# Three graph layers: the half of the edge tiles with fewer destinations through a dense matrix of 7 column chunks instead of 13, the other half gathered

**Trace summary.** One profiled execution on the slowest core, in us unless ns is written; L12 is line 12 of the kernel. 1 busy time (PEld: TensorE's weight loads), 2 busy tenths in 40 slices (PEclk: granted clock), 3 DMA queues, 4 the chain that ended last, 5 costly groups with the idle time before them and its releaser, 6 DMA issues. The chain is left out here.

```text
span 5345.2 us, 57754 instructions
## 1 busy us (share of the span) xinstructions
PE 3871.6 (72%) x17006; PEld 2627.4 (49%) x17006; DVE 2374.6 (44%) x8260; ACT 1139.1 (21%) x2513; POOL 2613.5 (49%) x2753
## 2 busy tenths in 40 slices
PE   5883666666666655555362889999889899889996
PEld 4662555555555544444330544444544445445453
DVE  4552444444544433433264354334454335454336
ACT  1222444544444433333211100000000000000001
POOL 0004344344443455445533466665566665666663
PEclk9996777776777666666575999999999999999998
DMA  7994445444454322112001566767677677767774
GB/s 170 380 396 152 181 156 182 145 172 166 148 188 147 106 61 59 56 52 63 22 25 55 204 252 260 273 254 273 254 261 266 254 268 265 265 252 267 269 268 153
DMA packets 265570, 1020.69 MB, mean 191 GB/s; under 512 B 66086, under 2 KB 114373, under 8 KB 227632
## 3 DMA queue, kind: packets, MB, share of 16 engines
q1 hardware_dynamic: 132060, 716.86, 35.7%
q0 software_dynamic: 102352, 248.59, 14.4%
q10 hardware_dynamic: 30852, 51.55, 2.8%
HBM read 797.16 MB, written 219.61 MB: 190 GB/s over the span
## 5 line engine op out<-in xcount | busy, mean ns | idle before, releaser
L557 POOL DMA_INDIRECT stage<-h_tab,earr x1536 | 1454.3, 947 | 879.9 <-issue 425.1
L1021 PE MATMUL bank<-arena,xr 128*128 128x512 f32 (+1 forms) x3822 | 1748.3, 600 | 57.6 <-issue 54.6
L528 POOL DMA_INDIRECT arena<-kv_tab,idxr x832 | 808.5, 972 | 1161.1 <-DVE arena L1307 889.4
L1021 PEld LDWEIGHTS bank<-arena,xr 128*128 128x128 f32 x3822 | 707.8, 194 | 808.3 <-issue 808.0
L1540 DVE TENSOR_TENSOR sums<-sums,bank 128x128 f32 x1536 | 437.2, 285 | 907.2 <-remote 706.4
L881 PE MATMUL bank<-oh,stage 128*128 128x128 f32 x1664 | 408.7, 371 | 341.2 <-issue 337.2
L1511 DVE TENSOR_SCALAR oh<-iota_j,earr 128x128 f32<-128x128 f32 x1536 | 557.6, 370 | 96.8 <-DVE sums L1531 29.8
L998 PEld LDWEIGHTS bank<-oh,stage 128*128 128x128 f32 x3072 | 398.2, 193 | 333.1 <-issue 332.2
L881 PEld LDWEIGHTS bank<-oh,stage 128*128 128x128 f32 x1664 | 338.4, 272 | 423.7 <-issue 422.1
L884 PE MATMUL bank<-oh,arena 128*128 128x128 f32 x1664 | 380.3, 367 | 196.2 <-issue 189.0
L646 ACT ACTIVATE arena<-arena,iota_p 128x512 f32<-128x512 bf16 x416 | 276.2, 712 | 1137.8 <-remote 1049.0
(11 more groups left out here) (217 smaller groups left out, 2887.6 us busy)
## 6 DMA issues: line engine op xcount, KB each, us to landing
arena<-a_tab SPq DMA_DIRECT2D x273, 1792.0 KB
a_tab<-stage SPq DMA_DIRECT2D x70, 1792.0 KB
a_tab<-sums POOLq DMA_DIRECT2D x21, 1792.0 KB, 13.4
kv_tab<-stage SPq DMA_DIRECT2D x48, 768.0 KB
arena<-rel_d SPq DMA_DIRECT2D x52, 512.0 KB
stage<-h_tab,earr POOLq DMA_INDIRECT x1536
arena<-key_d ACTq DMA_DIRECT2D x40, 512.0 KB, 10.7
arena<-in_edge_weight ACTq DMA_DIRECT2D x40, 512.0 KB, 13.4
```

Source lines behind the costliest of these rows:

```text
L528: G.indirect_dma_start(kv[b % 3][:, t, :], None, kv_tab, bass.IndirectOffsetOnAxis(idxr[:, b % 3, t:t + 1], 0))\
L557: G.indirect_dma_start(gring[:, (q % NG) * GRP + s, :], None, h_tab[l], bass.IndirectOffsetOnAxis(src_i[:, t:t + 1], 0)).then_inc(row_land ...
L1021: mm = M.matmul(o_[:, 0:cw], xr[:, n, :], abuf[B % NBUF][:, n % KB, 0:cw], start=n == 0, stop=n == NT - 1)
```

**Old kernel.**

| what | before |
|---|---|
| time, median of 3 runs | 5381.48 us |
| these runs, one by one | 5386.73, 5381.48, 5376.69 us |
| the profiled execution's span | 5345.2 us |
| PE busy | 3871.6 us (72%) |
| PE weight loads | 2627.4 us (49%) |
| DVE busy | 2374.6 us (44%) |
| ACT busy | 1139.1 us (21%) |
| POOL busy | 2613.5 us (49%) |
| moved by DMA | 1020.69 MB, 191 GB/s |
| graph layers begin (first row products) | 2968.9, 3748.6, 4525.3 us |

**Computes.**

```python
def layer0(x, src, dst, ntype, etype, ...):   # attention over the edges, N 6250, H 8, D 16, T 4, R 6
    k, q, v = (typed_linear(x, W, ntype).reshape(N, H, D) for W in (Wk, Wq, Wv))
    a = (typed_rel(k[src], rel_att, etype) * q[dst]).sum(-1) * rel_pri.T[etype] / sqrt(D)
    ex = exp(a - segment_max(a, dst)[dst])
    attn = ex / maximum(segment_sum(ex, dst)[dst], 1e-09)
    h = segment_sum(typed_rel(v[src], rel_msg, etype) * attn[:, :, None], dst).reshape(N, 128)
    h = typed_linear(h, Wa, ntype)
    h = h * gate + x * (1 - gate)
    return layernorm(x + h)
def gcn_conv(x, W, b, src, dst, ew):
    h = x @ W
    deg = segment_sum(ew, dst)
    dinv = where(deg > 0, rsqrt(deg), 0)
    return segment_sum(h[src] * (dinv[src] * ew * dinv[dst])[:, None], dst) + b
def layer1(x, src, dst, ew, ...):          # three graph layers; self loops of weight 1 are appended
    for W, b, g, be in three sets:
        x = batch_norm(gcn_conv(x, W, b, src, dst, ew), g, be)   # relu after the first two
    return x
# 106250 edges, sorted by dst; x: (6250, 128) f32
x = layernorm(x + layer0(x, ...))
x = layernorm(x + layer1(x, ...))
```

**Change tried.** A half of the tiles (416) goes through the dense matrix. At run time the kernel reads the first destination of tile 416: if it lies over 3125, the second half is taken, otherwise the first. The matrix has 3136 destination columns, from 0 or from 3125 on, and 416 own columns: 7 chunks. The other 416 tiles are gathered. POOL no longer clears parts of A; SP clears all of it during the attention, two blocks in a batch. 144 of the 416 scatters stand between the attention's gathers, from batch 28 on, 48 behind them and 224 behind POOL's addition. A node's own row is no longer added to each chunk through the identity matrix: 13 products with the layer's weights make them, and DVE writes them, multiplied, into the accumulator, in place of clearing it. The factors of all chunks and their statistics come after the last window. The core of the diff:

```diff
-T1 = 320
+T1 = 416
 KB = 7
 NBUF = 4
 LEAD = 24
 TAIL = 6
 QSTEP = 9
 KT = 8
-KR = 3
-SB = 36
-SPB = 9
+KR = 4
+SB = 28
+SPB = 6
 SY = 48
-ZC = 3
+ZPB = 2
...
-    WA = NP_ + T1
+    HALF = N // 2
+    WD = -(-(HALF + 1) // 64) * 64
+    WA = WD + T1
+    ND = -(-WA // 512)
     BPC = NT // KB
-    DCH = [NCH - 1] + list(range(NCH - 1))
+    DCH = [ND - 1] + list(range(ND - 1))
     dcols = lambda c: min(512, WA - 512 * c)
-    NBLK = NCH * BPC
-    zero_of = [BPC * c + k for c in DCH for k in range(BPC)]
-    zeros_by = lambda b: min(NBLK, BPC * ZC + (3 * b if b < 3 else 2 * b + 3))
+    NBLK = ND * BPC
+    zeros_by = lambda b: min(NBLK, ZPB * b)
...
-            for z in range(BPC * ZC):
-                if z:
-                    pool.wait_ge(kv_copied, z * NT // (BPC * ZC))
-                G.dma_start(a_flat[zero_of[z], :, :], hd[:, 0:KB * 512]).then_inc(a_zeroed[z // BPC], 16)
-                if z % BPC == 3 and z > 2 * BPC:
-                    j = z // BPC - 1
-                    if j == 1:
-                        pool.wait_ge(a_zeroed[0], 16 * BPC)
-                        pool.wait_ge(cell_ready, 1)
-                    pool.wait_ge(a_zeroed[j], 16 * BPC)
-                    pool.wait_ge(tot_added, 4 * j)
-                    for t in range(4 * (j - 1), 4 * j):
-                        scatter(t)
...
+            slots, first_of = {}, 0
             for b in range(SB, NB):
-                for k in range(SPB if b > SB else 4):
-                    slots.setdefault((b, k % NG if b > SB else 2 + k % 2), []).append((first_of, NCH - 1))
+                for k in range(SPB):
+                    slots.setdefault((b, k % NG), []).append(first_of)
                     first_of += 1
...
+                if b == SB:
                     pool.wait_ge(tot_ready, 1)
+                    for j in range(ND):
+                        pool.wait_ge(a_zeroed[j], 16 * BPC)
...
-                if l:
-                    for c, (c0, cw) in enumerate(CH):
-                        pool.wait_ge(rows_done, NCH * l + c + 1)
-                        G.memset(acc[:, c0:c0 + cw], 0.0).then_inc(acc_set, 1)
                 pool.wait_ge(rows_saved, 16 * NCH * (l + 1))
 
                 if l == 0:
                     if Q >= NG:
                         pool.wait_ge(sum_done, Q - NG + 1)
                     for s in range(GRP):
-                        t = T1 + q * GRP + s
+                        t = q * GRP + s
...
-                for k, rows in enumerate((key_d, ew)):
-                    act.dma_start(kew[:, c % KR, k, :], rows[c * KT * P:(c + 1) * KT * P].rearrange("(a e) -> a e", a=1)
+                for k, rows in enumerate((key_d, ew_d)):
+                    act.dma_start(kew[c % KR][:, k, :], rows[bass.ds(half_act * (T1 * P) + c * KT * P, KT * P)].rearrange("(a e) -> a e", a=1)
                                   .to_broadcast([P, KT * P])).then_inc(kew_in[c % KR], 16)
...
-                    o_, cw = bank[4 + (NCH * l + k) % 4], dcols(c)
+                    o_, cw = bank[4 + (ND * l + k) % 4], dcols(c)
                     B = NBLK * l + (NT * k + n) // KB
-                    if n == 0 and NCH * l + k >= 4:
-                        pe.wait_ge(dense_added, NCH * l + k - 3)
+                    if n == 0 and k < 4:
+                        pe.wait_ge(acc_set, NCH * (l + 1))
+                    if n == 0 and k >= 4:
+                        pe.wait_ge(dense_added, ND * l + k - 3)
                     if n == 0 and k == 4:
                         pe.wait_ge(aux_ready, l + 1)
                     if n % KB == 0:
                         pe.wait_ge(a_in[B % NBUF], 16 * (B // NBUF + 1))
-                    if n == NT - 1:
-                        for m in range(c * 4, min(NT, c * 4 + 4)):
-                            M.matmul(o_[:, (m - 4 * c) * P:(m - 4 * c + 1) * P], xr[:, m, :], ident[:, :],
-                                     start=False, stop=False)
                     mm = M.matmul(o_[:, 0:cw], xr[:, n, :], abuf[B % NBUF][:, n % KB, 0:cw], start=n == 0, stop=n == NT - 1)
...
+                if l:
+                    pe.wait_ge(dense_added, ND * l)
+                    pe.wait_ge(aux_ready, l)
+                for c, (c0, cw) in enumerate(CH):
+                    if c >= 4:
+                        pe.wait_ge(acc_set, NCH * l + c - 3)
+                    M.matmul(bank[4 + c % 4][:, 0:cw], wg[:, l, :], fm[:, c0:c0 + cw], start=True, stop=True).then_inc(own_done, 1)
                 q = 0
-                for k in range(NCH):
+                for k in range(ND):
...
+            def choose_half():
+
+                dve.wait_ge(edges_in, 16 * len(loads))
+                dl.link(V.tensor_copy(mid[:, 0:1], base_row[0:1, T1:T1 + 1]))
+                dl.link(V.tensor_scalar(mid[:, 1:2], mid[:, 0:1], HALF + 0.5, None, ALU.is_gt))
+                dl.inc(V.tensor_scalar(mid[:, 2:3], mid[:, 1:2], float(HALF), None, ALU.mult))
+                V.tensor_copy(half[:, :], mid[:, 1:2]).then_inc(half_ready, 1)
+                dve.wait_ge(half_ready, 1)
+
+            def cell_bases():
+
+                at = load_half(mybir.EngineType.DVE) * T1
+                V.tensor_scalar(scr[0:1, 3, :], base_row[0:1, bass.ds(at, T1)], mid[:, 2:3], None, ALU.subtract).then_inc(base_set, 1)
...
+            half_ = load_half(mybir.EngineType.DVE)
+            other = GT - half_ * GT
+            dl.inc(V.tensor_copy(rel_g, rel_c[:, bass.ds(other, GT)]))
+            V.tensor_copy(src_i, src_c[:, bass.ds(other, GT)]).then_inc(src_ready, 1)
+            dl.inc(V.tensor_copy(base_row[32:33, 0:GT], base_row[0:1, bass.ds(other, GT)]))
+            dl.inc(V.tensor_copy(base_row[32:33, GT:ET], base_row[0:1, bass.ds(half_ * T1, T1)]))
+            dve.wait_ge(src_ready, 1)
+            dl.link(V.tensor_copy(ew_g, ew_c[:, bass.ds(other, GT)]))
...
                     V.tensor_tensor(xr[:, n0:n1, :], bank[c % 4][:, 0:cw].rearrange("p (t f) -> p t f", f=D),
                                     nodec[:, n0:n1, H:H + 1].to_broadcast([P, n1 - n0, D]), ALU.mult).then_inc(hrow_ready, 1)
-                    if l == 0:
-                        V.memset(acc[:, c0:c0 + cw], 0.0).then_inc(acc_set, 1)
+                for c, (c0, cw) in enumerate(CH):
+                    dve.wait_ge(own_done, NCH * l + c + 1)
+                    V.tensor_tensor(acc[:, c0:c0 + cw], bank[4 + c % 4][:, 0:cw], big[:, c0:c0 + cw], ALU.mult).then_inc(acc_set, 1)
                 dve.wait_ge(acc_set, NCH * (l + 1))
+                first = load_half(mybir.EngineType.DVE) * HALF
...
-                    w = min(512, NP_ - 512 * c)
+                    w = min(512, WD - 512 * c)
                     dve.wait_ge(a_used, NBLK * l + BPC * (k + 1))
-                    a_ = acc[:, 512 * c:512 * c + w]
-                    V.tensor_tensor(a_, a_, bank[4 + (NCH * l + k) % 4][:, 0:w], ALU.add).then_inc(dense_added, 1)
-                    dve.wait_ge(dense_added, NCH * l + k + 1)
+                    a_ = acc[:, bass.ds(first + 512 * c, w)]
+                    V.tensor_tensor(a_, a_, bank[4 + (ND * l + k) % 4][:, 0:w], ALU.add).then_inc(dense_added, 1)
+                    dve.wait_ge(dense_added, ND * l + k + 1)
...
-                def finish(c):
-
-                    c0, cw = CH[c]
-                    dl.link(V.tensor_tensor(acc[:, c0:c0 + cw], acc[:, c0:c0 + cw], big[:, c0:c0 + cw], ALU.mult))
-                    dl.link(V.bn_stats(bst[:, c, :], acc[:, c0:min(c0 + cw, N)]))
...
-                    while left and final_after[left[0]] <= q and DCH.index(left[0]) < k:
-                        assert a == T1
-                        dve.wait_ge(win_added, GT * l + (q + 1) * GRP)
-                        finish(left.pop(0))
                 assert a == T1
-                while k < NCH:
+                while k < ND:
                     add_dense(k, GT)
                     k += 1
                 dve.wait_ge(win_added, GT * (l + 1))
 
 
-                for c in left:
-                    finish(c)
+                for c in range(NCH + 1):
+                    if c < NCH:
+                        c0, cw = CH[c]
+                        dl.inc(V.tensor_tensor(acc[:, c0:c0 + cw], acc[:, c0:c0 + cw], big[:, c0:c0 + cw], ALU.mult))
+                    if c:
+                        c0, cw = CH[c - 1]
+                        dl.wait(2 if 1 < c < NCH else 1)
+                        dl.inc(V.bn_stats(bst[:, c - 1, :], acc[:, c0:min(c0 + cw, N)]))
+                dl.wait()
```

More of the change, by code:

```diff
@@ L110, in gnn @@
     key_d = nc.dram_tensor("key_d", (EG * P * P,), F32, kind="Internal").ap()
+    ew_d = nc.dram_tensor("ew_d", (EG * P * P,), F32, kind="Internal").ap()
     negf_d = nc.dram_tensor("negf_d", (EG * P, P), F32, kind="Internal").ap()
@@ L213, in gnn @@
         o += 2 * 4 * P
-        scr = big[:, o:o + 5 * T1].rearrange("p (k t) -> p k t", k=5)
+        scr = big[:, o:o + 4 * T1].rearrange("p (k t) -> p k t", k=4)
         key = scr[:, 0, :]
```

(71 more changed lines are left out.)

93 lines of the change are left out of this document (42 added, 51 removed).

**After the run.** Faster: a run takes 5.6% less time than it did.

| what | before | after |
|---|---|---|
| time, median | 5379.08 us (4 runs) | 5079.77 us (4 runs, 5077.01 to 5081.29) |
| ratio of times | | 0.9442, 95% interval 0.9428 to 0.9455 |
| the profiled execution: its span | 5345.2 us | 5077.5 us, own time 5079.37 us |
| PE busy | 3871.6 us (72%) | 3117.6 us (61%) |
| DVE busy | 2374.6 us (44%) | 2306.8 us (45%) |

The change takes 299 us off. PE lost 754 us of busy time. The span of the profiled execution of before is 34 us under the median of its runs, so the two spans differ by 268 us only.

A forecast was written before the change was run, and what follows sets the result against it. PE was taken to bound the layers before, POOL's gathers, held up by DVE, after: 5381 - 432 (three layers) + 65 (scatters ahead of them) - 50 (first stages) = 4964 us. Predicted: 4965 us, between 4850 and 5110.

The forecast's parts named there:

- That PE (TensorE) was the bound in the layers before: Graph layers, 777 us each: PE's 13 chunks of 49 products bound them; six chunks fewer remove 253 us of PE work per layer.
- The sum: Layer after the change: 568 us of groups, some 45 us before, about 20 us behind: 633 us, 144 less; three save 432.
- That the gathers would reach the 1.25 us at which POOL issues them, with DVE's single-column additions on top: Graph layers: 416 gathers need 520 us at POOL's pace; DVE's additions in 52 of 104 groups raise this to 568 us.
- the 5.0 us of a group without columns: Graph layers: a group of four tiles without single-column additions fits into POOL's 5.0 us; 52 of 104 groups are such.
- a group with columns: Graph layers: a group of four tiles with two rounds of single-column additions takes DVE 5.93 us; 52 of 104 groups.
- That the scatters behind POOL's addition delay the layers only because these wait for the last one (+65 us): Ahead of the layers: 224 scatters, not 89, end 170 us later, about 85 us of it slack: +65 us, at most +85.
- That the first stages would take 50 us less: First stages: 21 clears leave POOL's queue against 24 more broadcasts, and about 40 fewer scatters fall among attention's gathers: 50 us less.

**Why the prediction was right, and where it was wrong.**

The time of 5079.77 us lies inside the predicted 4850 to 5110 us and the sign was right, but two steps failed, and a third came near in size with the wrong parts. The misses in size all made the gain smaller: the time is 115 us over the forecast of 4965 us and 30 us inside the range.

**That PE (TensorE) was the bound in the layers before.** This step failed. It was read from PE's busy time, 91% of a layer, and from POOL's stops, which looked like waiting for PE. With seven of thirteen chunks of the dense matrix loaded and multiplied, and the 512 gathered tiles kept, the kernel took 5379.52 us, ratio 0.9996 to before: 46% of the dense products gone, nothing gained. The sum came near all the same because it did not use this step: it counted the layer of after from gathers and DVE, not from PE. The layers go at the pace of their gathers: 1.443 us each before, and 1.462 us after. The whole gain of the layers is that of 96 gathers fewer in each of three: 96 x 1.44 = 138 us, less 8 us for the slightly slower pace (416 x 0.019) and some 10 us for multiplications and statistics that now stand behind the last window, makes 120 us, as measured (777 to 656 us). That there are fewer gathers is the main cause of the 299 us. This is worked out from the pace: fewer gathers with all 13 chunks kept were not run. There PE would have been in the way: it was busy for 713 us of the layer before, and 96 sums less, at 424.1 / 1536 = 0.28 us each, leave an estimated 686 us, more than the 656 us that the layer takes now.

**That the gathers would reach the 1.25 us at which POOL issues them, with DVE's single-column additions on top.** The sum gave 633 us a layer, the trace 655 us. The size is near, the composition is wrong. The term that was mis-sized is the 5.0 us of a group without columns, which took 5.78 us; a group with columns took about 6.0 us, where 5.93 us was forecast. Without the 416 column additions the kernel took 5067.2 us, 13 us less and not 144. With 2/7 of the bytes loaded it took 5082.67 us; with products a quarter as wide 5055.59 us; with 2 of 7 products 5047.86 us; with a ring of five groups instead of four 5073.91 us. In all of these the gathers came 1.445 to 1.46 us apart. POOL starts them every 1.25 us and then stops until it sees a sum done, with a lead of 8, 16 or 20 gathers; in 16 gathers that is 3.4 us.

**That the scatters behind POOL's addition delay the layers only because these wait for the last one (+65 us).** This step failed by its mechanism. The stretch from the attention to the layers grew by 143 us (257 to 400 us), and not because something waited for the last scatter: that was issued at 3008 us, 61 us before the first rows. Without the 224 scatters the kernel took 4840.55 us, 239 us less, and the stretch 160 us. Put as a price, that is (400 - 160) / 224 = 1.07 us for each scatter there; in the kernel before it was (257 - 160) / 89 = 1.09 us. The change moved 135 more of them into this stretch. While POOL issues, DVE and ACT start many of their instructions only 1.40 us, or half of that, after the one before, in place of 0.27 to 0.39 us; with gathers in place of the scatters it is the same (5075.69 us).

The Trainium skill, in SBUF — State Buffer, section Who interferes with whom, has DVE and GpSimd (POOL) exclude each other on a port pair that they share, and gives ACT ports of its own. In this case's trace ACT is slowed just as DVE is (0.39 to 1.40 us from one normalization to the next), so that lock cannot be the whole of it.

**That the first stages would take 50 us less.** This held: the trace has 43 us less (2712 to 2669 us at the attention's last window), 17 us of it by the first gather of the attention (422.8 to 406.1 us).

The errors add up and do not cancel: the layers gained 368 us instead of 432 us, the stretch ahead of them lost 143 us instead of 65 us, and the first stages brought 43 us instead of 50 us. By the spans that is 268 us, where 417 us were forecast, and by the runs 299 us.

Two things stay open. The first is what makes a gather cost 1.45 us in a layer and not 1.25 us. It does not follow the dense products, the loads, the columns or the lead; the sums on PE and the eight DVE instructions of a group (four weights, four additions) went with its gathers in every kernel and were never varied alone. The second is by what path POOL's indirect DMAs slow the other engines. The trace of the kernel after suggests that the two are one. In the second half of a layer a sum that PE ends at 4220.1 us is taken up by DVE and by POOL only at 4230.2 us, 3.4 us after POOL's last issue, and this comes back with each stop of POOL. Then POOL's own issuing would hold back the sum for which POOL stops. No run shows it: POOL's indirect DMAs would have had to be spread out or replaced.

**What to carry to other kernels.**

An engine at 91% in a stage is not shown to be its bound: compute the pace of the stage's repeated unit (here 1.44 us from gather to gather) and ask which count it follows; dropping 46% of the products without touching the gathers, one run, would have shown it before the change was written. Indirect DMAs of POOL have a price for the engines beside them, about 1.07 us each where a chain of short instructions runs on DVE and ACT; put them where the other engines have slack, or make them fewer. Here 224 scatters stand beside such a chain, and they cost 239 us, against the 299 us that the change gained. And a sum's row on PE does not tell when another engine sees it: compare its end with the start of the instruction that waits for it.

**What the runs showed of the hardware.**

- While POOL issued indirect DMAs back to back at 1.26 us, DVE started dependent additions of 128x128 often 1.40 us apart and not 0.27 us (14 us and not 2.45 us for a pair of node tiles), and ACT independent activations every 1.40 us and not every 0.39 us. Gathers of 512-byte rows and scatters of 4-byte elements did the same.
- DVE's slowdown began some 12 us after POOL began to issue (2718 us; the additions are 0.26 us apart until 2730.8 us), and lasted until about 20 us after the last scatter (3008 us; DVE at full pace from 3029 us), in the kernel before about 10 us after it. ACT, idle until 2935 us, still ran 25 activations in 9.72 us before it slowed.
- In the second half of layer 2 a sum that PE ended at 4220.1 us, 13 us into a run of 16 issues of POOL, was taken up by DVE at 4230.17 us, after POOL's last issue at 4226.8 us; one that ended 9 us into the run was taken up after 1.5 us.
- 128-row gathers in a loop with sums behind them came 1.44 to 1.48 us apart in all eleven kernels (with a lead of 8, counted behind the first wait of a layer), with PE busy from 50% to 92% of the stretch, though each was issued in 0.94 us with 0.30 us between. The Trainium skill, in Perfetto Trace Analysis, section Per-engine timelines, says to time GpSimd's instructions by the spacing of their starts and not by their reported duration; here the duration is 0.95 us, the spacing back to back 1.25 us, and the spacing that counted 1.45 us.
- With dense products of a quarter of the width the mean granted clock of the gathers' stretch was 0.67 of 2.4 GHz and not 0.90, so PE stood at its lower level of 1.2 GHz for more of it, and the time did not follow.
